# Two transformer layers on eight cores: hand-over by 128 channels, one query and key unit ahead of the first score, gate rows by transfer

### What is the reference?

```python
ada = silu(c) @ W_ada + b_ada              # per sequence: six rows of 288
shift1, scale1, gate1, shift2, scale2, gate2 = split(ada, 6)
h = layernorm(x) * (1 + scale1) + shift1
x = x + gate1 * attention(h)               # 16 heads of 18, 512 tokens, then W_proj
h = layernorm(x) * (1 + scale2) + shift2
x = x + gate2 * (gelu(h @ W_fc1 + b_fc1) @ W_fc2 + b_fc2)   # 288 -> 1152 -> 288
# two such layers, float32 in and out; the second has affine layernorms and an exact gelu
```

### Which lines change?

Three parts. `lo_done` is raised three times for each half: after each 128-channel block and after the tail; the first tile of the first unit that reads a half (`qk` unit 2, `fc1` unit 0) starts on the first block as soon as it is there, with the products in another order, and at the very start it also waits for the weights block by block. The unit `qk` 1 of the first half moves from among the scores to directly ahead of the first. The gate rows no longer go through TensorE, a PSUM bank and ScalarE: SyncE issues one transfer for each gate, from 32 equal rows in SBUF to 128 partitions, and the readers wait for `gate_in`.

```diff
-    return steps + [("sel", layer, 0, 6), ("sel", layer, 0, 7), ("sel", layer, 1, 0), ("sel", layer, 1, 1)]
+    return steps + [("sel", layer, 0, 6), ("sel", layer, 0, 7), ("sel", layer, 1, 0), ("sel", layer, 1, 1), ("qk", layer, 0, 1)]
...
-    at = [(-13, ("qk", layer, 0, 1)), (-12, ("sel", layer, 1, 2)), (-11, ("qk_out", layer, 0, 1)),
+    at = [(-12, ("sel", layer, 1, 2)), (-11, ("qk_out", layer, 0, 1)),
...
+                elif kind == "ada_gate":
+                    layer, ch = args
+                    part, j = ada_part(layer, ch)
+                    taken_out(sp, "ada_row", layer, part)
+                    sp.dma_start(gate[:, layer, ch // 3, :], ada_rows[32 * j:32 * (j + 1), None, 0:C].to_broadcast([32, P // 32, C])).then_inc(gate_in, 16)
...
+            def first_tile(ps, left, right, tokens, before, weights=None):
+
+                for f in range(2):
+                    pe.wait_ge(tokens, before + f + 1)
+                    if weights:
+                        pe.wait_ge(w_low, f + 1)
+                    for i, (a, w) in enumerate(((f, f), (2 + f, f), (f, 2 + f))):
+                        mm(ps, left(w), right(a), start=(f == 0 and i == 0), stop=False)
+                pe.wait_ge(tokens, before + 3)
+                if weights:
+                    weights_ready(pe, *weights)
+                return mm(ps, left(4), right(4), start=False, stop=True)
...
-                elif kind == "ada_gate":
-                    layer, ch = args
-                    part, j = ada_part(layer, ch)
-                    taken_out(pe, "ada_row", layer, part)
-                    n = 32 * len(ADA_PARTS[layer][part])
-                    ps, done = bank_to_fill(pe, *step)
-                    mm(ps[:, 0:C], ident[0:n, 32 * j:32 * j + 1].to_broadcast([n, P]), ada_rows[0:n, 0:C], start=True, stop=True).then_inc(done, 1)
...
+                    if u == 2:
+                        first_tile(tiles[0], weights[0], tokens, lo_done[0], 3 * (2 * layer + h), opening)
+                    else:
+                        pe.wait_ge(lo_done[0], 3 * (2 * layer + h + 1))
+                        split_products(tiles[0], weights[0], tokens)
+                    last = split_products(tiles[1], weights[1], tokens)
                     last.then_inc(done, 1)
...
+                    if u == 0:
+                        first_tile(tiles[0], weights[0], tokens, lo_done[1], 3 * (2 * layer + h))
+                    else:
+                        pe.wait_ge(lo_done[1], 3 * (2 * layer + h + 1))
+                        last = split_products(tiles[0], weights[0], tokens)
...
-                elif kind == "ada_gate":
-                    layer, ch = args
-                    ps, free = bank_filled(act, *step)
-                    fn(gate[:, layer, ch // 3, :], ps[:, 0:C], ACT.Copy).then_inc(free, 1)
...
-                        last = v.tensor_tensor(tile[:, 2 + f, :], whole[:, f, :], tile[:, f, :].bitcast(F32), ALU.subtract)
-                    last.then_inc(lo_done[n], 1)
+                        v.tensor_tensor(tile[:, 2 + f, :], whole[:, f, :], tile[:, f, :].bitcast(F32), ALU.subtract).then_inc(lo_done[n], 1)
```

More of the change, by code:

```diff
@@ L87, in ada_part, with gates_until @@
     return next((n, part.index(ch)) for n, part in enumerate(ADA_PARTS[layer]) if ch in part)
+def gates_until(layer, part):
+    return sum(ch % 3 == 2 for a in range(layer + 1) for n, chunks in enumerate(ADA_PARTS[a]) if (a, n) <= (layer, part) for ch in chunks)
 def schedule():
@@ L281, in bank_units @@
             add(s, n, (EMPTIED_BY[kind],) + args)
-        elif kind in ("s1", "s2", "sel", "ada_row", "ada_t", "ada_gate"):
+        elif kind in ("s1", "s2", "sel", "ada_row", "ada_t"):
             add(s, n, s)
@@ L369, in two_layers @@
         cond_exp, cond_step, ada_in, b2_in = sem("cond_exp"), sem("cond_step"), sems("ada_in", 3), sem("b2_in")
-        ada_step, gate_ready = sem("ada_step"), sem("gate_ready")
+        ada_step, gate_ready, gate_in = sem("ada_step"), sem("gate_ready"), sem("gate_in")
         w_in, w_gated, w_high, w_low = sems("w_in", W_RING), sem("w_gated"), sem("w_high"), sem("w_low")
@@ L680, in _ @@
                     layer, h, u = args
-                    pe.wait_ge(lo_done[0], 2 * (2 * layer + h + 1))
-                    weights_ready(pe, layer, W_QKV_TAIL)
+                    opening = (layer, W_QKV_TAIL) if (layer, h, u) == (0, 0, 2) else None
+                    if not opening:
+                        weights_ready(pe, layer, W_QKV_TAIL)
                     ps, done = bank_to_fill(pe, *step)
[L684 to L687, removed]
+                    cols = [slice(C * which + HD * first, C * which + HD * (first + heads)) for which, first, heads in QK_UNITS[u]]
+                    rows = HD * QK_UNITS[u][0][2]
+                    weights, tokens = [Weights(w_qkv, c) for c in cols], Acts(h, slice(0, HALF))
+                    tiles = [ps[0:rows, HALF * b:HALF * (b + 1)] for b in range(2)]
+                    if u == 2:
[4 more added lines that the diff above has]
+                    last = split_products(tiles[1], weights[1], tokens)
                     last.then_inc(done, 1)
@@ L704, in _ @@
                     ps, done = bank_to_fill(pe, *step)
-                    pe.wait_ge(lo_done[0], 2 * (2 * layer + tt // HT + 1))
+                    pe.wait_ge(lo_done[0], 3 * (2 * layer + tt // HT + 1))
                     weights_ready(pe, layer, W_QKV_TAIL)
@@ L779, in _ @@
                     layer, h, u = args
-                    pe.wait_ge(lo_done[1], 2 * (2 * layer + h + 1))
                     weights_ready(pe, layer, W_FC1_TAIL)
                     ps, done = bank_to_fill(pe, *step)
-                    for f in range(2 * u, min(2 * u + 2, FT)):
-                        last = split_products(ps[:, HALF * (f % 2):HALF * (f % 2 + 1)], Weights(w_fc1, slice(P * f, P * (f + 1))),
-                                              Acts(1, slice(0, HALF)))
+                    tiles = [ps[:, HALF * b:HALF * (b + 1)] for b in range(2)]
+                    weights, tokens = [Weights(w_fc1, slice(P * f, P * (f + 1))) for f in range(2 * u, min(2 * u + 2, FT))], Acts(1, slice(0, HALF))
+                    if u == 0:
[3 more added lines that the diff above has]
+                        last = split_products(tiles[0], weights[0], tokens)
+                    if len(weights) == 2:
+                        last = split_products(tiles[1], weights[1], tokens)
                     last.then_inc(done, 1)
@@ L830, in _ @@
                         bank_filled(act, "ada_t", *before)
-                        for ch in ADA_PARTS[before[0]][before[1]]:
-                            if ch % 3 == 2:
-                                bank_filled(act, "ada_gate", before[0], ch)
+                        wait(act, gate_in, 16 * gates_until(*before))
                     if (layer, part) == (0, 1):
-                        act.wait_ge(lo_done[0], 4)
+                        act.wait_ge(lo_done[0], 6)
                     ps, free = bank_filled(act, *step)
@@ L852, in _ @@
                     if before:
-                        act.wait_ge(lo_done[before[0]], 2 * (2 * before[1] + before[2] + 1))
+                        act.wait_ge(lo_done[before[0]], 3 * (2 * before[1] + before[2] + 1))
                     if (n, layer, h) == (1, 0, 0):
                         bank_filled(act, "ada_t", 1, 1)
-                        bank_filled(act, "ada_gate", 1, 5)
+                        act.wait_ge(gate_in, 16 * gates_until(1, len(ADA_PARTS[1]) - 1))
                     if layer == 0:
@@ L1212, in _ @@
                     layer = args[0]
-                    taken_out(pool, "ada_gate", layer, 2)
-                    taken_out(pool, "ada_gate", layer, 5)
+                    pool.wait_ge(gate_in, 16 * gates_until(layer, len(ADA_PARTS[layer]) - 1))
                     pool.wait_ge(b2_in, 32)
```

### What did one profiled run look like?

How to read it: one execution, slowest core, us unless ns; L and a number is a source line. 1 busy time by engine, 2 the same in 40 slices (tenths; PEclk the granted TensorE clock), 3 DMA queues, 4 the chain that set the end, 5 groups by cost and what they waited for, 6 DMA issues and landing times.

```text
span 273.9 us, 5429 instructions; the slowest of 8 cores (270.7 to 273.9 us)
## 1 busy us (share of the span) xinstructions
PE 254.3 (93%) x1914; PEld 196.6 (72%) x1914; DVE 179.3 (65%) x401; ACT 151.4 (55%) x299; POOL 102.1 (37%) x90
## 2 busy tenths in 40 slices
PE   7987989999999898999899988899999998999995
PEld 6677858765656464788799978776666655878995
DVE  4488365976857886239756656988888785067451
ACT  5328333676877658671234453658888568570320
POOL 4530002939999903002230106749990012022120
PEclk9999799999999999999999999999999999999999
DMA  3992400366624202000000000056000000000101
GB/s 65 264 270 25 136 0 2 100 158 185 204 68 100 61 19 90 1 2 0 2 0 2 0 1 2 5 152 173 24 4 1 3 2 4 0 0 2 43 2 43
DMA packets 12077, 15.19 MB, mean 55 GB/s; under 512 B 3298, under 2 KB 9256, under 8 KB 12052
## 3 DMA queue, kind: packets, MB, share of 16 engines
q1 hardware_dynamic: 11908, 14.79, 19.9%
q10 hardware_dynamic: 144, 0.07, 0.1%
HBM read 14.12 MB, written 0.59 MB: 54 GB/s over the span
## 4 chain that ended last, share of the span: by engine, by line
PE 47%; DVE 15%; issue 14%; POOL 10%; DMA 5%; SPq 4%; ACT 2%; DVEq 0%; ACTq 0%; POOLq 0%
PE ps L609 15%; PE ps L738 6%; PE ps L755 5%; PE ps L800 5%; PE ps L722 5%; DVE mx L1107 4%; POOL w_fc L1251 3%; PE ps L657 3%; PE ps L610 2%; DMA probs<-L_cond_b_ada 2%; POOL w_stage L1247 2%; SPq L593 2%; DMA w_stage<-L_cond_fc_b 2%; POOL hid L1269 1%; POOL rstd L1256 1%
## 5 line engine op out<-in xcount | busy, mean ns | idle before, releaser
L1107 DVE TENSOR_REDUCE mx<-ps 128x1 f32<-128x512 f32 x128 | 82.0, 682 | 21.6 <-PE ps L722 21.4
L921 ACT ACTIVATE probs<-ps 128x512 f32<-128x512 f32 x128 | 71.3, 599 | 29.4 <-PE ps L738 29.3
L738 PE MATMUL ps<-q_stack,k_stack 128*128 128x512 f32 x128 | 54.3, 439 | 0.9 <-DMA q_stack<-hid 0.9
L722 PE MATMUL ps<-k_stack,q_stack 128*128 128x512 f32 x128 | 49.3, 402 | 2.1 <-ACT q_stack L890 2.1
L738 PEld LDWEIGHTS ps<-q_stack,k_stack 128*128 128x128 f32 x128 | 23.6, 188 | 16.1 <-issue 11.2
L755 PE MATMUL ps<-probs,v_sb 128*32 128x256 f32 x512 | 34.3, 385 | 0.0
L609 PE MATMUL ps<-hpost,w_fc 128*128 128x256 f32 x216 | 31.6, 287 | 0.8 <-DVE hpost L1075 0.8
L609 PEld LDWEIGHTS ps<-hpost,w_fc 128*128 128x128 f32 x216 | 28.6, 191 | 3.2 <-issue 1.6
L800 PE MATMUL ps<-w_fc,hid 128*128 128x288 f32 x216 | 30.4, 296 | 0.4 <-DVE hid L1169 0.4
L800 PEld LDWEIGHTS ps<-w_fc,hid 128*128 128x128 f32 x216 | 29.1, 188 | 0.8 <-issue 0.8
L722 PEld LDWEIGHTS ps<-k_stack,q_stack 128*128 128x128 f32 x128 | 23.6, 189 | 5.6 <-ACT q_stack L890 2.4
(11 more groups left out here) (145 smaller groups left out, 418.8 us busy)
## 6 DMA issues: line engine op xcount, KB each, us to landing
w_stage<-L_cond_W_fc SPq DMA_DIRECT2D x4, 576.0 KB
w_stage<-L_cond_fc_w SPq DMA_DIRECT2D x4, 576.0 KB
uf<-L_cond_ada_w SPq DMA_DIRECT2D x3, 576.0 KB
probs<-L_cond_W_ada SPq DMA_DIRECT2D x2, 576.0 KB
q_stack<-hid SPq DMA_DIRECT2D x64, 2.0 KB
residual<-x SPq DMA_DIRECT2D x2, 288.0 KB, 5.2
w_stage<-L_cond_W_qkv SPq DMA_DIRECT2D x2, 288.0 KB
uf<-L_cond_W_ada SPq DMA_DIRECT2D x1, 576.0 KB
```

Of the source, the lines that this page charges most:

```text
L722: mm(ps[:, :], q_stack[:, i, p, q0:q0 + P], k_stack[:, p, :], start=True, stop=True).then_inc(done, 1)
L738: mm(ps[:, :], k_stack[:, p, P * kt:P * (kt + 1)], q_stack[:, :, p, :], start=True, stop=True).then_inc(done, 1)
L921: fn(probs[:, n % 2, t % GROUP, :], ps[:, :], ACT.Exp, scale=SCALE).then_inc(free, 1)
L1107: v.tensor_reduce(mx[:, G % MX_RING, qt, 2 * pp + i:2 * pp + i + 1], ps[:, :], AX.X, ALU.max, negate=True).then_inc(free, 1)
```

### What were the times without the change?

| | before |
|---|---|
| measured times, us | 295.68, 275.81, 275.94 (median 275.94) |
| profiled execution | 275.72 us, span 273.9 us on its slowest core |
| spans of the eight cores, us | 270.8, 273.7, 271.5, 271.0, 272.4, 273.9, 270.7, 273.9 |
| their mean granted clock | 1.0, 1.0, 1.0, 1.0, 0.993, 0.993, 1.0, 0.994 |
| busy: PE, DVE, ACT, POOL | 254.3, 179.3, 151.4, 102.1 us (93, 65, 55, 37%) |
| chain that ended last | PE 47%, DVE 15%, issue 14%, POOL 10%, DMA 5% |

### What was predicted before the run?

TensorE was taken to bound the kernel almost everywhere, on the slowest core. Terms 1.4 + 1.4 + 0.5 + 1.0 + 1.0 = 5.3 us, 4.9 kept: 275.9 to 271.0 us, range 268.6 to 273.6.

### Faster or slower?

Run time went down by 2.6%.

The changed kernel takes 268.77 us (median of four runs, 268.55 to 269.47) where the median of the four runs of the kernel before is 276.25 us. One of those four (295.68 us) fell in a slower state of the chip, and such runs are left out of every ratio and count here. The ratio is 0.9739, 95% interval 0.971 to 0.9767: 7.2 us. The profiled execution took 268.88 us; the spans of the eight cores are 263.6 to 267.1 us, where they were 270.7 to 273.9.

The account below looks back on a forecast made before the run.

Parts of the forecast that it names:

- the unit ahead of the first score: Before each layer's first score: fills gaps of 1.00 and 1.06 us, but delays VectorE's maxima; 1.0 of 2.1 us counted.
- Hand-over: Opening and second half of the tokens: 0.7 us each; later, before fc1 and second layer's unit: about 1.4 us together.
- The clock: After the 1.55 us gap: a shorter gap may avoid the drop, some 1.5 us on this core; 0.5 counted.
- Gates: Four products of about 0.5 us leave TensorE; VectorE and ScalarE near their limits in the attention: 1.0 of 2.0 counted.
- The discount of 0.4 us: Off the whole sum: of 5.3 us only 4.9 kept, since shifted work meets other waits.

### Why the forecast had the right direction and too little of the gain

The forecast was 271.0 us, from five terms that added up to 5.3 us, of which it kept 4.9; the change brought 7.2 (268.77 us, ratio 0.9739). It held a gain under 2% the likelier outcome (0.59, against 0.40 for more), and 2.6% came. That 268.77 lies inside the stated range, 0.2 us from its lower end, is owed to the width of the range.

**Main cause.** TensorE stopped standing still at the hand-overs and ahead of the first scores, and this lies on the path that sets the end. With the hand-over by blocks alone the kernel gained 3.4 us, with the unit ahead of the first score alone 2.6 us, with the gate transfers alone 1.0 us. The three ratios multiply to 0.9749, the whole change measured 0.9739. Each part shortens stages of its own, by the same amount on every core whose clock stayed up: the hand-over 0.60 and 0.70 us at the second half of the two layers, the unit 1.23 and 1.08 us at the first scores, the transfers 0.97 us at the pair of gates made there.

**The step that failed: the unit ahead of the first score.** This unit of query and key products was moved to fill a gap of about 1 us in each layer. The forecast took 2.1 us of closed gaps and gave half back, because the first score moves later "and VectorE's maxima with it": 1.0 us. That part alone measured 0.9906 of the kernel before (0.9878 to 0.9934), 2.6 us. VectorE was not the limit there: it had idled 0.83 us between its second and third maximum, behind the same unit of products, and from its first maximum to the ninth it took 8.65 us in place of 10.32. Nothing came back behind the first scores: the stage after them took 14.34 us on every core with the unit moved and without. The forecast read no row of VectorE for this step; the one with the 0.83 us was in the trace of the kernel before.

**Hand-over: right within its spread.** Starting the first tile on one block of 128 channels was to close 2.8 us of gaps, and the kept clock 0.5; alone they measured 3.4 us (interval 1.7 to 5.2). At the opening and at the first layer's second half it counted 0.7 us each, and about 0.6 came at both. For the later places it counted 1.4 us beside waits of 0.39, 0.39 and 0.94 us, which add up to 1.7, without a word on the difference. Undoing it at the first layer's second half only, the place of the longest gap, cost 1.3 us by the medians; the stage there grew by 0.9 us on every core.

**The clock: small, as counted.** Three of eight cores ran the stretch before the first score at a mean granted clock of 0.90. On the slowest of them seven products took 1.5 us instead of 0.9, and the two stages there 1.5 us more than on the cores at 1.00. The forecast counted 0.5 of this. Filling the gap ahead of the drop with useless products brought 1.00 on all eight, and a ratio of 0.999 (0.9966 to 1.0014): the slowest core of that run later stood still for 2.05 us, until rows of maxima arrived, and its clock was 0.73 in the 5 us around that wait's end. In the changed kernel only 2 of 32 cores (four executions) have a mean clock of 0.994 or less, where it was 86 of 256 in the kernel before. But the gain does not hang on that: the cores that kept 0.998 or more went from 271.93 to 265.06 us on average, 6.9 of the 7.2. By this estimate the 0.5 has the right size; no run shows it by itself.

**Gates: the right number, for another reason.** Of the 2.0 us of gate products that left TensorE, 1.0 was counted and 1.0 measured. The reason given, VectorE and ScalarE near their limits in the attention, was not shown. The pair of gates that is made at the first scores brings its length in full: the stage with it is 0.97 us shorter on every core, alone and in the whole change. Behind the second pair TensorE waits longer: on the slowest core 0.53 and 1.90 us near 86 and 89 us. The maxima are ready there at 82.6 us, but SyncE first issues the next layer's weights, until 86.9 (changed kernel; DVE is VectorE, SPq are SyncE's issues):

```profile
82.20 0.41 DVE L1135 TENSOR_TENSOR hid<-ps,hid 4x256 fp32r<-4x256 f32 x1 [0.38 <-ACT hid L931]
84.09 2.83 SPq L562 DMA_DIRECT2D w_stage<-L_cond_wv  x3
86.58 0.63 PE L655 MATMUL ps<-ident,on 128*128 128x128 f32 x4 [0.53 <-DVE on L1157]
86.96 2.51 SPq L603 DMA_DIRECT2D q_stack<-hid  x4
89.33 0.50 PE L761 MATMUL ps<-q_stack,k_stack 128*128 128x512 f32 x1 [1.90 <-DMA q_stack<-hid]
```

The slowest core before waited 0.82 us at that transfer. Putting two gates back on TensorE (those of the second layer's modulation rows, which are made during the first layer's attention) cost 0.8 us with overlapping intervals, and 0.5 us in the mean over all cores. That they are worth nothing, as one core's trace suggests, does not hold in the mean and stays open for the slowest core.

**The discount of 0.4 us** for shifted work meeting other waits was not needed: the parts add up. The waits near 90 us for rows of maxima and for VectorE's copy beside GpSimd are seen in the traces; that they set a bound for the whole is not shown, since no run moved SyncE's issues or GpSimd's work.

### What carries over to other kernels?

When an instruction is moved ahead of a wait, look at the idle time of the next engine between its first few instructions before giving part of the gain back: if that idle time ends on the moved work, it closes too. A wait for a whole tile can often be split along the contraction, and six products of a sum can run before its last operand is there. Repairing a clock drop on some cores need not help the slowest core: here some cores then lost their clock at a later wait. Fill the gap in one cheap run before counting on it. When the slowest of eight cores is too noisy to judge a part, compare the length of the stage that it touches, core by core, and the mean over the cores.

### What was not expected of the hardware?

**The clock fell after some gaps and not after others.** In one profile of the kernel before, the same gap of 1.55 to 1.57 us at the second half stood on all eight cores; three then ran at a mean clock of 0.90 up to the first score, five at 1.00. The opening's gap does not part them: 0.80 to 1.17 us on the three, 0.80 to 1.32 on the five. With that one hand-over put back into the changed kernel, the gap was 1.72 us and all eight cores kept 1.00, one of them with an opening gap of 0.78 us. And in the changed kernel two cores waited about as long near 86 us (1.95 and 1.98 us): one ran the stretch from 80 to 100 us at 0.91, the other at 1.00. What decides stays open.

**A copy on VectorE nine times as long beside GpSimd.** In the changed kernel on another core (265.6 us) the copy of the last channels, 128x128 from SBUF to SBUF, took 2.05 us, where its median is 0.228 us, and TensorE waited 1.98 us for it:

```profile
84.35 2.00 POOL L1271 TENSOR_TENSOR w_qkv<-w_stage,w_qkv 128x864 fp32r<-128x864 f32 x1
84.38 2.05 DVE L1157 COPY on<-on 128x128 f32<-128x128 f32 x1
...
86.58 0.63 PE L655 MATMUL ps<-ident,on 128*128 128x128 f32 x4 [1.98 <-DVE on L1157]
```

GpSimd's subtraction started 0.03 us earlier, and the copy ended 0.08 us after it. This is no chance of one core: on all eight this copy took between 0.57 and 2.05 us and ended 0.08 or 0.09 us after the GpSimd instruction that had started before it. The Trainium skill, "SBUF — State Buffer", section "SBUF: two separate sides", says that VectorE, in a mode that uses two ports, and GpSimd share one pair of SBUF ports as an exclusive lock, held for the whole instruction by whichever starts first; it names a float32 copy from SBUF to SBUF as such a case. This trace agrees: 2.05 us beside 2.00 us. Where such a meeting falls differs from core to core; it is one reason why TensorE's waits at this place, 0.75 to 2.43 us in all, differ by 1.7 us within one execution.
